# Mixture-of-experts feed-forward stage: tokens gathered by ids found on TensorE in place of scattered rows, and a plain fp32 shared expert

### What is the reference?

```python
x = x + attention(layernorm(x))              # x (8, 512, 256)
x = x + cross_attention(layernorm(x), ctx)   # ctx (8, 1601, 256)
xf = layernorm(x).reshape(-1, 256)
scores = sigmoid(xf @ gate_w.T + lb_bias)
topw, topi = top_k(scores, 2)
topw = topw / (topw.sum(-1, keepdims=True) + 1e-08)
for e in range(8):
    m = topi == e
    sel = m.any(axis=-1)
    wmean = (topw * m).sum() / maximum(m.sum(), 1)
    y = (silu(xf @ expert_gate_w[e].T) * (xf @ expert_up_w[e].T)) @ expert_down_w[e].T
    out = out + where(sel[:, None], y * wmean, 0)
out = out + (silu(xf @ shared_gate_w.T) * (xf @ shared_up_w.T)) @ shared_down_w.T
x = x + out
```

### What does the change do?

The scatter, the sorted list of inputs and its clearing to zero (two writes of 4,992 KB issued in the retention stage) are gone. The normalised rows are stored as they are; VectorE builds one-hot tables in bf16 of each choice's place and tile, 32 small matmuls a half turn them into the token ids of each expert tile, and GpSimd gathers every expert tile by these ids (78 indirect DMAs of 128 rows, up to 14 ahead). The logits of all eight groups come first; GpSimd normalises the second half's rows. The shared expert becomes plain fp32 matmuls without the split, two groups before the expert tiles and six behind them; the result gathers and adds start within the expert tiles and go on between the shared groups.

```diff
...
             pool.wait_ge(consts, 16 * NCONST)
@@ -1233,30 +1231,23 @@
 HALVES = 2
 HG = NG // HALVES
 HTILES = NT // HALVES
+CHOICES = HTILES * TOPK
 LOADED = 3
-BATCHES = (HTILES * TOPK + E - 1) // LOADED
+BATCHES = (CHOICES + E - 1) // LOADED
 XTILES = LOADED * BATCHES
 ROWS_MAX = XTILES * P
-X_SLOTS = 3
+X_SLOTS = 14
...
-    def __init__(self, nc, ctx):
-        self.zero = ctx.enter_context(nc.sbuf_tensor("s_zero", [P, D], F32))
-        self.zero_set = ctx.enter_context(nc.semaphore("s_zero_set"))
-        self.zeroed = ctx.enter_context(nc.semaphore("s_zeroed"))
-        self.x = [nc.dram_tensor(f"sorted_x{h}", [ROWS_MAX, D], F32, kind="Internal").ap() for h in range(HALVES)]
+EARLY = 2
+assert XTILES == CHOICES + E - 1
+class Rows:
+    def __init__(self, nc):
+        self.x = [nc.dram_tensor(f"rows_x{h}", [HTILES * P, D], F32, kind="Internal").ap() for h in range(HALVES)]
         self.y = [nc.dram_tensor(f"sorted_y{h}", [ROWS_MAX, D], F32, kind="Internal").ap() for h in range(HALVES)]
...
-                h, i = divmod(k, BATCHES)
-                if i == 0:
-                    sp.wait_ge(scattered[h], 16 * HTILES * TOPK)
-                at_least(sp, xT_filled, LOADED * (k - X_SLOTS + 1))
-                src = rows.x[h][i * LOADED * P:(i + 1) * LOADED * P, :]
-                sp.dma_start(xt[:, k % X_SLOTS], src.rearrange("(n p) d -> p n d", p=P)).then_inc(xt_loaded[k % X_SLOTS], 16)
+            for n in range(NG):
+                h, i = divmod(n, HG)
+                if h == 0:
+                    sp.wait_ge(xn_ready, n + 1)
+                else:
+                    sp.wait_ge(xn_shifted, (i + 1) * TT)
+                sp.dma_start(rows.x[h][i * T:(i + 1) * T, :].rearrange("(t p) d -> p t d", p=P),
+                             xn[:, n * TT:(n + 1) * TT, :]).then_inc(xn_stored[h], 16)
...
             def turn(n):
-                pe.wait_ge(xn_ready, n + 1)
-                at_least(pe, logits_drained, n)
-                at_least(pe, xnT_split, n * KT)
+                if n < HG:
+                    pe.wait_ge(xn_ready, n + 1)
+                else:
+                    pe.wait_ge(xn_shifted, (n - HG + 1) * TT)
+                if n >= 2:
+                    pe.wait_ge(xnT_kept, (n - 1 if n <= HG else n) * KT)
                 for f in range(KT):
                     for t in range(TT):
-                        m = pe.transpose(ps[:, MISC + f, t * P:(t + 1) * P], xn[:, n * TT + t, f * P:(f + 1) * P], ident[:])
+                        m = pe.transpose(ps[:, turn_bank(n) + f, t * P:(t + 1) * P], xn[:, n * TT + t, f * P:(f + 1) * P],
+                                         ident[:])
                     m.then_inc(turned, 1)
             def to_logits(n):
-                pe.wait_ge(xs_kept, n * KT + KT)
-                pe.wait_ge(xnT_split, n * KT + KT)
+                pe.wait_ge(xnT_kept, n * KT + KT)
+                h, i = divmod(n, HG)
+                o = ps[:, SMALL if h == 0 else UP, i * TT * E:(i + 1) * TT * E]
                 for t in range(TT):
                     for kk in range(KT):
-                        m = pe.matmul(ps[:, MISC, t * E:(t + 1) * E], xs[:, kk, t * P:(t + 1) * P],
+                        m = pe.matmul(o[:, t * E:(t + 1) * E], xnT[:, kk, n * T + t * P:n * T + (t + 1) * P],
                                       gate_w[:, kk, :], start=kk == 0, stop=kk == KT - 1)
-                m.then_inc(logits_filled, 1)
...
+            def find_ids(h):
+                pe.wait_ge(placed, h + 1)
+                for c in range(CHOICES):
+                    m = pe.matmul(ps[:, SMALL, IDS_AT:IDS_AT + 2 * XTILES], to_place[:, c, :], to_id[:, c, :, :],
+                                  start=c == 0, stop=c == CHOICES - 1)
+                m.then_inc(ids_filled, 1)
             def gate_up(n, j):
                 number = n * SH + j
-                cols = slice((n % HG) * T, (n % HG + 1) * T)
-                pe.wait_ge(xnT_split, (n + 1) * KT)
-                if number == S_HALF:
+                cols = slice(n * T, (n + 1) * T)
+                if number == 0:
+                    pe.wait_ge(ws_loaded, 16 * 3)
+                if number == EARLY * SH:
                     pe.wait_ge(e_done, ALL)
                     pe.wait_ge(eT_kept, ALL)
-                    pe.wait_ge(wmean_ready, 1)
                 at_least(pe, silu_done, number - 1)
-                product(ps[:, GATE + j, :], lambda part, kk: wg[part][:, kk, j * P:(j + 1) * P],
...
-                        lambda part, kk: xnT[part][:, kk, cols]).then_inc(gate_filled, 1)
-                at_least(pe, hid_done, number - 1)
-                product(ps[:, UP + j, :], lambda part, kk: wu[part][:, kk, j * P:(j + 1) * P],
-                        lambda part, kk: xnT[part][:, kk, cols]).then_inc(up_filled, 1)
+                for kk in range(KT):
+                    m = pe.matmul(ps[:, GATE + j, :], wg[:, kk, j * P:(j + 1) * P], xnT[:, kk, cols],
+                                  start=kk == 0, stop=kk == KT - 1)
+                m.then_inc(gate_filled, 1)
+                if number == 0:
+                    pe.wait_ge(logits_drained, HALVES)
+                at_least(pe, hid_done, number)
+                for kk in range(KT):
+                    m = pe.matmul(ps[:, UP, :], wu[:, kk, j * P:(j + 1) * P], xnT[:, kk, cols],
+                                  start=kk == 0, stop=kk == KT - 1)
+                m.then_inc(up_filled, 1)
             def down(n, j):
-                pe.wait_ge(hid_split, n * SH + j + 1)
-                if (n, j) == (HG, 0):
+                pe.wait_ge(hid_done, n * SH + j + 1)
+                if (n, j) == (EARLY, 0):
                     pe.wait_ge(y_kept, ALL)
                 for t in range(TT):
                     if j == 0 and t % 2 == 0:
                         at_least(pe, down_drained, (n - 1) * 2 + t // 2 + 1)
-                    for i, (l, r) in enumerate(SPLIT_PASSES):
-                        m = pe.matmul(ps[:, DOWN + t // 2, (t % 2) * D:(t % 2 + 1) * D],
-                                      hid[l][:, j, t * P:(t + 1) * P], wd[r][:, j, :],
-                                      start=j == 0 and i == 0 and t % 2 == 0,
...
@@ -1514,23 +1525,26 @@
                           start=True, stop=True).then_inc(y_filled, 1)
             pe.wait_ge(consts, 16 * NCONST)
+            turn(0)
             for n in range(HG):
-                turn(n)
+                turn(n + 1)
                 to_logits(n)
-            pe.wait_ge(w_split, S_SPLITS)
-            for m in range(HG):
-                gate_up(m, 0)
-                if m:
-                    down(m - 1, 1)
-                gate_up(m, 1)
-                if m == 0:
-                    pe.wait_ge(logits_drained, HG)
-                    rank(0, MISC + 1)
-                    pe.wait_ge(slots_ready, 1)
-                turn(HG + m)
-                down(m, 0)
-                to_logits(HG + m)
-            down(HG - 1, 1)
+            for n in range(HG, NG):
+                if n + 1 < NG:
+                    turn(n + 1)
+                to_logits(n)
+                if n == HG + 1:
+                    rank(0)
+            gate_up(0, 0)
...
                     pe.wait_ge(sums_ready, 1)
-                    pe.matmul(ps[:, UP + 1, T // 2:T // 2 + 2 * E], ones[:], sums[:], start=True, stop=True).then_inc(sums_filled, 1)
-            for m in range(HG, NG):
-                gate_up(m, 0)
-                if m > HG:
-                    down(m - 1, 1)
-                gate_up(m, 1)
-                down(m, 0)
-            down(NG - 1, 1)
+                    pe.wait_ge(ids_ready, HALVES)
+                    pe.matmul(ps[:, SMALL, SUMS_AT:SUMS_AT + 2 * E], ones[:], sums[:], start=True,
+                              stop=True).then_inc(sums_filled, 1)
+            for n in range(EARLY, NG):
+                gate_up(n, 0)
+                gate_up(n, 1)
+                down(n, 0)
+                down(n, 1)
...
             def keep_turned(n):
-                at_least(act, logits_filled, n)
-                if n >= HG:
-                    act.wait_ge(up_filled, (n - HG + 1) * SH)
-                cols = slice((n % HG) * T, (n % HG + 1) * T)
                 for f in range(KT):
                     act.wait_ge(turned, n * KT + f + 1)
-                    nc.scalar.activation(xnT[0][:, f, cols], ps[:, MISC + f, :], ACT.Copy)
-                    nc.scalar.activation(xs[:, f, :], ps[:, MISC + f, :], ACT.Copy).then_inc(xs_kept, 1)
+                    nc.scalar.activation(xnT[:, f, n * T:(n + 1) * T], ps[:, turn_bank(n) + f, :],
+                                         ACT.Copy).then_inc(xnT_kept, 1)
...
+            for n in range(len(ROOTS) - 1):
+                root(n)
             for n in range(HG):
                 keep_turned(n)
+                if n == 0:
+                    root(len(ROOTS) - 1)
             sigmoid(0)
+            for n in range(HG, NG):
+                keep_turned(n)
             sigmoid(1)
```

(192 more changed lines are left out.)

177 lines of the change are left out of this document (51 added, 126 removed).

### What did one profiled run look like?

The page is one execution under the profiler, slowest core; times in us unless marked ns, Lnnn a source line. Parts: engine busy times, 40 slices in busy tenths (PEclk is TensorE's granted clock), DMA queues, the critical chain, the costliest instruction groups (busy, mean ns, idle before and its releaser), DMA issues. The chain is left out here.

```text
span 2196.9 us, 35579 instructions
## 1 busy us (share of the span) xinstructions
PE 1921.0 (87%) x12028; PEld 1004.6 (46%) x12028; DVE 1531.1 (70%) x3120; ACT 1233.3 (56%) x2476; POOL 426.0 (19%) x514
## 2 busy tenths in 40 slices
PE   6898895789999999999999999999999855558893
PEld 4665664434434444444444444444433234436673
DVE  6888884677787787787787787788789344232344
ACT  2311312157767777777777777777777732124441
POOL 1100102202103113112112112212210003240334
PEclk9999997589989999999999999999999976678997
DMA  7300002442521621621621621621610021123553
GB/s 239 122 0 0 0 1 77 80 76 76 94 61 63 108 61 57 114 61 54 117 61 51 120 61 50 120 61 41 130 31 2 1 76 46 53 94 121 163 184 100
DMA packets 82493, 166.14 MB, mean 76 GB/s; under 512 B 12176, under 2 KB 54544, under 8 KB 82192
## 3 DMA queue, kind: packets, MB, share of 16 engines
q1 hardware_dynamic: 76192, 147.35, 28.4%
q0 software_dynamic: 6144, 16.79, 2.4%
HBM read 95.72 MB, written 67.65 MB: 74 GB/s over the span
## 5 line engine op out<-in xcount | busy, mean ns | idle before, releaser
L1157 DVE TENSOR_REDUCE x_mx<-x_ps 128x1 f32<-128x512 f32 x1536 | 975.5, 684 | 221.3 <-PE x_ps L902 212.4
L1062 ACT ACTIVATE x_probs<-x_ps 128x512 f32<-128x512 f32 (+1 forms) x1664 | 894.3, 597 | 281.8 <-PE x_ps L966 275.9
L966 PE MATMUL x_ps<-x_qst,x_kst 50*128 50x512 f32 (+1 forms) x1664 | 595.7, 453 | 24.0 <-ACT x_probs L1062 21.8
L902 PE MATMUL x_ps<-x_kst,x_qst 48*128 48x512 f32 x1536 | 574.8, 462 | 17.6 <-DMA x_kst<-k_parts 11.0
L950 PE MATMUL x_ps<-x_probs,x_vst 128*17 128x512 f32 (+1 forms) x3328 | 446.7, 609 | 4.8 <-ACT x_ou L1045 4.8
L902 PEld LDWEIGHTS x_ps<-x_kst,x_qst 48*128 48x128 f32 x1536 | 240.3, 191 | 435.2 <-DVE x_mx L1157 288.8
L966 PEld LDWEIGHTS x_ps<-x_qst,x_kst 50*128 50x128 f32 (+1 forms) x1664 | 243.3, 183 | 116.3 <-ACT x_probs L1062 110.8
L1094 POOL TENSOR_TENSOR x_vst<-x_v_all,x_bv 128x768 f32<-128x768 f32 x64 | 66.5, 1069 | 379.5 <-ACT x_v_all L1020 300.8
L285 ACT ACTIVATE r_qwide<-r_qT,r_headmask 128x512 f32<-128x512 f32 x128 | 80.0, 709 | 105.0 <-DVE r_qT L435 105.0
L214 PE MATMUL r_ps<-r_qwide,r_kT 128*128 128x512 f32 x256 | 116.2, 602 | 10.0 <-DVE r_vz L441 10.0
L888 PE MATMUL x_ps<-x_ctxT,x_wk 128*128 128x256 f32 (+1 forms) x448 | 123.5, 402 | 0.0
(11 more groups left out here) (221 smaller groups left out, 2201.3 us busy)
## 6 DMA issues: line engine op xcount, KB each, us to landing
x_kst<-k_parts SPq DMA_DIRECT2D x192, 200.1 KB, 8.5
k_parts<-x_kp SPq DMA_DIRECT2D x16, 1601.0 KB, 5.9
x_ctxT<-in_ctxT SPq DMA_DIRECT2D x8, 1601.0 KB, 8.2
x_qst<-q_parts SPq DMA_DIRECT2D x192, 64.0 KB, 2.9
sorted_x<-s_zero SPq DMA_DIRECT2D x2, 4992.0 KB, 29.6
f_xt<-sorted_x SPq DMA_DIRECT2D x26, 384.0 KB
sorted_y<-f_yt SPq DMA_DIRECT2D x26, 384.0 KB
q_parts<-x_qp SPq DMA_DIRECT2D x8, 1024.0 KB, 4.2
```

The costliest lines, as they stand in the source:

```text
L902: m = pe.matmul(o, qst[mg][rows, pair, t * P:(t + 1) * P], kst[mg][rows, pair, i * 512:(i + 1) * 512], start=True, stop=True)
L966: pe.matmul(ps[0:w, n % S_BANKS, :], kst[g][rows, pair, c * P:c * P + w], qst[g][rows, pair, :], start=True, stop=True).then_inc(s_filled, 1)
L1062: nc.scalar.activation(probs[0:w, s % (2 * GH), :], ps[0:w, s % S_BANKS, :], ACT.Exp, scale=HD ** -0.5).then_inc(exp_done, 1)
L1157: nc.vector.tensor_reduce(out=mx[:, 2 * pair + half, t, i:i + 1], in_=o, axis=AX.X, op=ALU.max).then_inc(drained_v, 1)
```

### How fast was the old version?

| What | us |
|---|---|
| time, median of 3 (lowest, highest) | 2126.75 (2122.39, 2129.96) |
| span of the profiled execution (the only time that it has) | 2196.9 |
| PE busy over the span | 1921.0 (87%) |
| DVE busy, ACT busy, POOL busy | 1531.1, 1233.3, 426.0 |

### What did the forecast say?

No one engine bounds the stage; PE waits for front chains, scatters and last gathers. Tiles to 1995, 15 us stalls, 62 and 5 us gave 2077 to 2095 (100 to 120 less, or 50); taking 75 gave 2052 us, range 2005 to 2092.

### Did it help?

The kernel now needs 2.9% less time.

| | time, us (median) | ratio to before (95% interval) |
|---|---|---|
| before | 2124.57 | |
| changed | 2067.96 | 0.9713 (0.9661 to 0.9765) |
| changed, measured again | 2071.31, before 2124.04 | 0.9743 (0.9706 to 0.9780) |

The change gains 57 us; 75 were forecast. The profiled execution of the changed kernel took 2066.13 us, its span is 2064.3 us.

What follows compares the result with a forecast made beforehand.

Steps and rivals of the forecast that it cites:

- scatters that hold the kernel up: First scatter in the feed-forward stage: a stall of 25.9 us, and a like one in the second, would mostly go.
- The base of the sum: Feed-forward stage taken as 418 us of a profiled span that is 70 us above the timed median.
- its unexplained waits: Waits without a known cause in the profile before, about as much as its 70 us above the timed median.
- The branch without them: If the timed runs hardly have the unexplained waits, only about 50 us are gained instead of 100 to 120 us.
- The 15 us set aside for stalls by gathers: Allowance of 15 us in the feed-forward stage for stalls from gathers, after the scatters' stalls mostly go.
- 1995 + 62 + 5 = 2062 us: Expert tiles done at 1995, six shared groups adding 62 us, and an end of 5 us instead of 25.
- The front: Before the tiles: about 4.5 us for each group's logits, all at about 1822; two shared groups end at about 1850.
- The search for ids: Id tables of the first half add about 10 us on DVE, partly behind two shared groups.
- a plain fp32 shared group: Shared expert on PE: 10.3 us a group in plain fp32 against 8.4 us with fp32r.
- 15 us more work: Plain fp32 adds about 15 us of PE work in eight shared groups, but without the waits on split parts.
- The tiles: 78 expert tiles at 1.63 us, with ids and adds among them, take about 145 us, to 1995 instead of 2127.
- The way to a slower kernel: 142 indirect transfers instead of 128 bring a stall whatever their direction: about 2150 us; chance of slower 0.05.

### Why was the prediction right, and where it was off?

**The outcome.** The changed kernel is 57 us faster, by 2067.96 us against 2124.57 us. The feed-forward stage takes 283.6 us instead of 337.3 us in profiles of ordinary executions, and the rest of the kernel is the same (the stage starts at 1780.7 and 1781.0 us). The main cause of the 53.7 us is that TensorE waits less: in the old stage it is busy for 252 of 337 us, in the new one for 261 of 284 us. The gather is not the cause by itself: with the scatter put back into the new kernel, without gather and search, the stage takes 299.0 us, 38.3 us less than before.

**The parts.** They are read from the new kernel with four shared groups in front of the expert tiles, as before, whose stage takes 296.2 us. First, that is 41 us less than in the old kernel: 19 us are expert tiles that no longer wait for their inputs (151.5 to 132.3 us), 16 us a shorter way to the first tile, and 6 us the end. The old kernel with plain fp32 and with each load issued ahead of the store has 27.2 of these 41 us, and its first tile comes as early (102.2 us against 103.1 us from the stage's start). The other 13.9 us lie in the tiles (138.0 to 132.3 us) and in the end (69.9 to 60.8 us), where the adds now start among the tiles; no run separates the edits that gave them. Second, 12.6 us come from the move of two shared groups behind the expert tiles. There TensorE otherwise runs out of work while 32 result gathers go out 1.25 us apart.

**What the gather is worth.** The forecast counted on scatters that hold the kernel up. In the old kernel they don't: left out, they shortened the stage by 1.0 us and changed the time from 2128.15 to 2121.1 us, ratio 0.9971 with an interval from 0.9936 to 1.0005. With only two groups in front they would: the scatter put back into the new kernel lengthens the stage by 15.4 us, since the first tile then waits for all 32 scatters of its half and comes 97.7 us after the stage's start instead of 82.4 us. With four groups in front it comes at 103.1 us anyway. So the gather gains little by itself, and is what the moved groups need; the new kernel with scatter and four groups in front was not run.

**The base of the sum: the term that was too large.** The forecast took the stage's 418 us from a profile of an execution that was 70 us longer than the timed ones, saw that its unexplained waits came to the same 70 us, and took 75 us as a middle between "about 50 us" without them and 100 to 120 us with them. A second profile of the old kernel (span 2118.3 us) has none of those stalls. The branch without them was the right one: 53.7 us by the stage. The 15 us set aside for stalls by gathers did not occur either. The steps of the forecast, without these 15 us, put the end of the new kernel at 1995 + 62 + 5 = 2062 us of the span, and the measured span is 2064.3 us. These steps were built from undisturbed rows and held no stalls, so nothing was to be taken off for them; the forecast of 2052 us took the 75 us off the timed 2127 us instead and fell below its own sum. That 2067.96 us lies in the range of 2005 to 2092 us owes something to the width of that range.

**The front.** All logits were forecast at about 1822 us and the first tile at 1850 us; they came at 1837.6 and 1863.1 us. A group's logits and turning take 5.0 us, not 4.5, with TensorE at 1.2 GHz until about 1840 us, and TensorE waits 4.5 us, until 1802.25 us, behind ScalarE's last square root. Moving that root made the stage 4.6 us shorter. The search for ids hardly touches this path, much as forecast: TensorE waits 0.22 us for the tables and spends 1.35 us on 32 small matmuls, and without the search the first tile comes 0.4 us earlier and the stage is 3.9 us shorter.

**fp32.** The forecast had 10.3 us for a plain fp32 shared group against 8.4 us for three fp32r passes over split values. The profiles show 10.3 us (four products of 1.72 us for gate and up and 3.45 us for down) against 8.3 us, and the whole of six groups took 62.0 us, from 1998.3 to 2060.3 us, as forecast. What it priced as 15 us more work, "but without the waits on split parts", is a gain in sum: put alone into the old kernel, plain fp32 makes the way to the first tile 17.6 us shorter, since TensorE no longer waits for the splits, and the rest 7.0 us longer; the kernel is faster by a ratio of 0.9927 (0.9889 to 0.9966).

**The tiles.** The forecast gave them 145 us from 1850 us; they took 135 us, from 1863.1 to 1998.3 us. The front was 13 us too early and the tiles 10 us too long, and it is luck that both errors nearly cancel. It named no reason for a gain here, but there is one: in the old queue each load of three tiles stood behind a store that waits for results. The load put ahead of the store made the old kernel faster by a ratio of 0.9927 (0.9890 to 0.9964), and brought the tiles from 151.5 to 136.2 us. So most of this gain came from issuing the loads earlier, and none from the kind of DMA: with plain loads of scattered rows, 14 tiles ahead, the tiles take 132.8 us, against 132.7 us with gathers.

**The way to a slower kernel.** It was that 142 indirect transfers bring stalls whatever their direction. No such stall is in either profile of the changed kernel; a gather takes 0.97 to 1.01 us of GpSimd and lands 2.7 us after its issue at the least, 3.3 us (rows of a tile) and 3.0 us (results) at the median. The Trainium skill, "DMA: Bandwidth & Descriptors", section "Anatomy of one DMA", gives a fit of 2.0 us plus bytes over 436e3 for a transfer by GpSimd, which makes an estimate of 2.3 us for these 128 KB; every gather of the changed kernel took longer than that.

### What carries over to other kernels?

Before a profile is used as the base of a sum, its span is set beside the timed runs; if it is longer by as much as the waits that nothing explains, the sum goes without them, or the kernel is profiled again. Work that doesn't depend on the last results, as two of the shared groups here, belongs where another engine's serial tail would leave TensorE empty, and a faster way to start the next phase pays only once that work has been moved out of its way. A queue that serves both loads and stores should issue the load first whenever the store waits for results: two swapped lines, run alone, made the stage 15.3 us shorter, over a quarter of the 53.7 us that the rebuilt stage gained.

### What did the runs show of the hardware?

TensorE stayed at 1.2 GHz from about 1790 to 1840 us in the changed kernel, although its rows show it busy for 20.00 us of 20 from 1820 us on. It ran fp32 transposes of 128 columns and logits matmuls of 8 columns there, with a weight load each. The 512-column products began at 1837.5 us; from 1840 to 1845 us the granted clock is 0.97, then 1.00. With one extra 512-column matmul for each group, and six at the start, the granted clock from 1820 to 1840 us was 0.94. The Trainium skill, "TensorE: Matmul & The Clock Gate", section "What's actually happening", says that the clock is set by how busy the engine has been lately; by the busy time in these rows alone the two runs can't be told apart in that stretch, since both show 20.00 us of 20. What made the difference is not shown further: the wide matmuls came earlier as well as being wide.

In one execution of the old kernel TensorE, VectorE and ScalarE nearly stopped for 25.92 us (busy for 3.27, 2.07 and 0.59 us of it) and for other stretches, about 70 us in all, with no releaser in the records. GpSimd's scatters went out every 1.26 us meanwhile, until the half's last. It did not come again in any other profile, and its cause stays open.
